# Last norm and residual sum: from a phase of their own into the last two chunks of the layers

## The edit

The fourth block is dropped, and with it the meeting of all engines and the clearing of semaphores ahead of it. Its work goes into the slots of chunks (6, 0) and (6, 1), one chunk of tokens at a time: `outputs_at` says that slot (6, 0, k=2) finishes chunks 0 and 1, slot (6, 0, k=3) chunk 2 and slot (6, 1, k=3) chunk 3. In each of these slots the new code stands last on every engine. The transposes go to PSUM that the tiles no longer use: chunks 0 and 1 to the two banks of `pj`, 2 and 3 to those of `tb`. The stores are written behind SP's last slot, and ahead of SP's waits on seven load semaphores which used to end the block.

```diff
+            out_bank = [bank[:, r * BANK:(r + 1) * BANK] for bank in (pj, tb) for r in range(2)]
...
+            l_full, normed3, out_made, stored = (sem2(x) for x in ("l_full", "normed3", "out_made", "stored"))
+            stats3, power3, apply3, _, _ = group_norm("ln3", sb)
...
+            LAST_TILE = NT * DEPTH - 1 + COUNT0
+            LAST_CHUNKS = (DEPTH - 1) * NCH + COUNT0
+
+            def outputs_at(l, c, k):
+
+                if isinstance(l, int) and l == DEPTH:
+                    return {(0, 2): (0, 1), (0, 3): (2,), (1, 3): (3,)}.get((c, k), ())
+                return ()
...
                     run_slots(sp, chunk)
+                    for n in range(NT // 4):
+                        sp.wait_ge(out_made, n + 1)
+                        rows = slice(4 * n, 4 * n + 4)
+                        sp.dma_start(out[:, n * BANK:(n + 1) * BANK, :].rearrange("a (n p) c -> p (a n) c", p=P),
+                                     xin[:, rows, :]).then_inc(stored, 16)
+                    sp.wait_ge(stored, 16 * (NT // 4))
                     for q, count in ((consts_loaded, CONSTS), *((q, DEPTH) for q in w_loaded),
...
+                            for m in outputs_at(l, c, k):
+                                power3(g, m)
...
+                    def out_stats(m):
+                        v.wait_ge(l_full, m + 1)
+                        stats3(v, m, tiles_of(out_bank[m]))
+
+                    def out_rows(m):
+                        apply3(v, m, yrow_tiles(m), tiles_of(out_bank[m])).then_inc(normed3, 1)
+                        v.wait_ge(normed3, m + 1)
+                        rows = slice(4 * m, 4 * m + 4)
+                        v.tensor_tensor(xin[:, rows, :], xin[:, rows, :], yrow[:, rows, :], ALU.add).then_inc(out_made, 1)
...
+                            for m in outputs_at(l, c, k):
+                                out_stats(m)
+                            for m in outputs_at(l, c, k):
+                                out_rows(m)
...
+                    def turn_out(m):
+                        pe.wait_ge(y_made, chunk_done(LAST_CHUNKS + m))
+                        pe.wait_ge(*((v_made, done(LAST_TILE)) if m < 2 else (turn_taken[1], done(LAST_TILE))))
+                        for k in range(4):
+                            t = 4 * m + k
+                            last = pe.transpose(out_bank[m][:, k * P:(k + 1) * P], Y[:, 1 + t * P:1 + (t + 1) * P], ident[:])
+                        last.then_inc(l_full, 1)
...
+                            for m in outputs_at(l, c, k):
+                                turn_out(m)
...
-            clear_semaphores(ctx)
-
-
-        with ExitStack() as ctx:
...
```

## The program it belongs to

```python
x = x + _layernorm(_L0_attn_ref(_layernorm(x)))
x = x + _layernorm(_L0_ffn_ref(_layernorm(x)))      # the change concerns the outer norm and + of this line

# _L0_ffn_ref, six times:
x = attn_layer(shift_tokens(x), Wqkv[i], q_scale[i], k_scale[i], Wo[i]) + x   # windows of 32, 16 heads of 64
x = ffn_layer(shift_tokens(x), ln_g[i], ln_b[i], W1[i], b1[i], W2[i], b2[i]) + x  # norm, W1, gelu gate, W2
```

## Baseline

| | us |
|---|---|
| median of three runs | 2352.11 (2350.71 to 2353.52) |
| the profiled execution's own time | 2354.17 |
| its span in the trace | 2350.0 |
| PE busy | 2163.6 (92% of the span) |
| DVE busy | 2005.9 (85%) |
| ACT busy | 1742.3 (74%) |
| POOL busy | 1135.5 (48%) |

### Its profile

One profiled execution on the slowest core, in us unless ns is written; L12 is line 12 of the kernel. 1 busy time (PEld: TensorE's weight loads), 2 busy tenths in 40 slices (PEclk: granted clock), 3 DMA queues, 4 the chain that ended last, 5 costly groups with the idle time before them and its releaser, 6 DMA issues. The chain is left out here.

```text
span 2350.0 us, 54287 instructions
## 1 busy us (share of the span) xinstructions
PE 2163.6 (92%) x21396; PEld 1330.1 (57%) x21396; DVE 2005.9 (85%) x2768; ACT 1742.3 (74%) x2070; POOL 1135.5 (48%) x507
## 2 busy tenths in 40 slices
PE   5899999995699999999999999999999999999994
PEld 2333332323366666666666666666666666666662
DVE  6579899704799999999999999999999999999984
ACT  2345565693588888888888888888888888888872
POOL 1000000002666666666666666666656666666640
PEclk7789999997899999999999999999999999999998
DMA  5200000002011111101111111111111101111000
GB/s 140 57 12 13 11 12 6 1 1 88 19 38 37 28 46 54 39 28 36 57 37 41 34 46 46 37 38 33 51 46 37 38 28 54 48 35 41 28 29 27
DMA packets 54852, 87.97 MB, mean 37 GB/s; under 512 B 16265, under 2 KB 37575, under 8 KB 54599
## 3 DMA queue, kind: packets, MB, share of 16 engines
q1 hardware_dynamic: 54599, 84.46, 12.9%
HBM read 29.51 MB, written 4.19 MB: 14 GB/s over the span
## 5 line engine op out<-in xcount | busy, mean ns | idle before, releaser
L968 POOL TENSOR_TENSOR prod_s<-qk_n,tab 128x1024 f32<-128x1024 f32 x192 | 456.1, 2376 | 538.8 <-DVE qk_n L1103 538.8
L1363 PE MATMUL pj<-wqkv_sb,xs 128*128 128x512 f32 x1152 | 562.3, 611 | 14.0 <-ACT xs L1230 7.2
L1052 POOL TENSOR_TENSOR rnorm<-ssum,minus_half 128x32 f32<-128x32 f32 x96 | 521.9, 5436 | 32.8 <-DVE ssum L1097 29.2
L524 ACT ACTIVATE probs<-st 128x1024 f32<-128x1024 f32 (+3 forms) x320 | 272.6, 894 | 207.3 <-PE st L612 104.7
L453 DVE TENSOR_REDUCE mpart<-sc 128x1 f32<-128x512 f32 (+3 forms) x640 | 347.5, 602 | 80.2 <-PE sc L589 51.8
L1363 PEld LDWEIGHTS pj<-wqkv_sb,xs 128*128 128x128 f32 x1152 | 197.5, 191 | 167.0 <-issue 149.9
L1091 DVE TENSOR_REDUCE ssum<-squares 128x16 f32<-128x1024 f32 x192 | 228.5, 1210 | 36.2 <-ACT squares L1241 34.6
L1117 DVE TENSOR_TENSOR prod_c<-prod_c,prod_s 128x1024 f32<-128x1024 f32 x192 | 234.6, 1222 | 3.3
L1110 DVE TENSOR_TENSOR prod_c<-qk_n,tab 128x1024 f32<-128x1024 f32 x192 | 233.1, 1214 | 0.1
L1255 ACT ACTIVATE qbd<-tb 64x1024 f32<-64x1024 f32 x192 | 195.2, 1017 | 50.5 <-PE tb L1372 49.4
L1391 PEld LDWEIGHTS sb<-kt,qbd 128*64 128x64 f32 x6144 | 205.1, 145 | 46.6 <-issue 46.6
(11 more groups left out here) (133 smaller groups left out, 3832.7 us busy)
## 6 DMA issues: line engine op xcount, KB each, us to landing
v_odd<-v_even SPq DMA_DIRECT2D x96, 384.0 KB, 3.5
v_odd<-v_even SPq DMA_DIRECT2D x96, 128.0 KB, 3.4
wqkv_sb<-in_L_ffn_Wqkv_dram SPq DMA_DIRECT2D x18, 512.0 KB, 3.7
q_rows<-q_parts SPq DMA_DIRECT2D x48, 96.0 KB
k_rows<-k_parts SPq DMA_DIRECT2D x12, 384.0 KB
wo_sb<-in_L_ffn_Wo_dram SPq DMA_DIRECT2D x6, 512.0 KB, 4.1
rot<-const_rot_dram SPq DMA_DIRECT2D x1, 2048.0 KB, 9.1
w_sb<-in_L_ffn_W_dram SPq DMA_DIRECT2D x6, 341.0 KB
```

The lines of the kernel that those rows point to most:

```text
L524: a.activation(probs[n % 2][:, 2 * r:2 * r + 2, off:BANK], st_bank[r][:, :, off:BANK], ACT.Exp, scale=float(DK) ** -0.5).then_inc(exp_done ...
L968: eng.tensor_tensor(dst[:, :, ::-1, :], src, table.broadcast_to([P, HEADS, 2, DIM_HEAD // 2]), ALU.mult).then_inc(sin_done[p], 1)
L1052: g.tensor_tensor(rnorm[:].rearrange("p k h -> p (k h)"), ssum[:].rearrange("p k h -> p (k h)"), minus_half[:, 0:2 * HEADS], ALU.pow).then ...
L1363: last = pe.matmul(pj[:, r * BANK:(r + 1) * BANK], xs[s][:], wqkv_sb[:, cols], start=True, stop=True)
```

## Expected

The program's end was taken to bound it: DVE awaiting PE, a serial last FFN, then the last block. -9.81 + 5.55 + 0.46 + 0.2 = -3.6 us, giving a median of 2348.5, range 2345.9 to 2351.7.

## Measured

About level: a run takes 0.24% less time than it did.

The changed kernel takes 2347.35 us (median of 20 executions, 2342.8 to 2351.5), the kernel before, with as many, 2352.64. The ratio is 0.9976 with a 95% interval of 0.9969 to 0.9982, so 5.6 us faster, 4.2 to 7.3 (0.18% to 0.31%). Forecast were 3.6.

A forecast was written before the change was run, and what follows sets the result against it.

The forecast's parts named there:

- The likeliest band: Whole kernel: a change of at most 4.7 us (0.2%) either way, given a chance of 0.74.
- The step that failed: Whole execution: the profiled time falls from 2354.17 to 2350.6, the full -3.6 us sum, with no term outside the span.
- Removed behind the last `Y`: From the last Y to DVE's last sum: 15.41 us shrinks to 5.60 for chunk 3 alone, 9.81 us gained.
- Chunks 0 and 1: Behind W2 of chunk 2: their transposes start late, so DVE's 7.50 us delays the last tile's Z by 5.55 us.
- Rival (d): Chunks 0 and 1 do hide in DVE's 10.69 idle us: -8.8 us, 2343.3; chance 0.04.
- The clock at `ffn_turn`: Last FFN: PE's longer pause lowers the clock, so ffn_turn takes 1.12 us instead of 0.66, costing 0.46 us.
- The wait of the last FFN's first `hid`: Last FFN: chunk 2's DVE work fits ahead of hid, which still waits about 1 us for PE; no cost.
- SP's seven waits: Program end on SP: seven long-fulfilled semaphore waits behind the wait for the stores, taken as 0.2 us.
- The first features: Last FFN: first feature stays slow at 3.64 us, the next at full clock with 1.94; no added cost.
- rival (b): Last FFN: clock returns one feature later, second W1 pair 3.64 us for 1.94; -1.9 us, 2350.2; chance 0.17.
- Rival (c): Last FFN: clock stays low to the end and the kernel is slower, +2.8 us, 2354.9; chance 0.04.
- (a): Last FFN: clock returns sooner, before ffn_turn_back; -4.7 us, 2347.4, or -5.2, 2346.9 if ffn_turn stays fast; chance 0.15.

The follow-up runs named there:

- e9_bpad: Kernel before plus 30 useless semaphore increments behind the last work of PE, POOL and DVE and ahead of SP's store waits; 2352.24 us, ratio 0.9996.
- e1_early: Changed kernel with PE's eight transposes of chunks 0 and 1 moved from behind W2 of chunk 2 to behind the last tile's turn_probs; 2339.5 us, ratio 0.9944.
- e4_clear: Changed kernel with the clearing of the layers' semaphores put back, behind everything; 2347.89 us, ratio 0.9983.
- e5_short: Changed kernel with chunk 3 alone put back into a block of its own behind the layers, without clearing; 2347.38 us, ratio 0.9981.
- e8_pad: Changed kernel plus 30 useless semaphore increments behind each engine's last work, on SP ahead of the stores; 2349.13 us, ratio 0.9983.
- e3_block: Kernel before, last norm still its own block, but sharing the layers' semaphores and PSUM, so nothing is cleared between; 2353.62 us, ratio 1.0004.
- e6_best: e1_early plus 12 and 24 idle identity transposes in PE's pauses, and DVE's chunk 2 scaling and sum behind the last hid; 2339.14 us, ratio 0.9940.

## Afterwards

### Why the prediction was right or wrong

**The time and the forecast size.** 2347.35 lies in the range, and the direction was right. The size was not: 5.3 us between the medians, 5.6 by the ratio, for 3.6, which lies outside the ratio's interval. The likeliest band, within 0.2%, had 0.74 and did not come by the median ratio; faster by over 0.2% had 0.24 and did, though the interval's near end, 0.18%, still lies within the band. Some of the nearness of 2347.35 to 2348.5 is luck: two terms that the sum did not have, 2.35 us less outside the span and 1.6 us more for a slow `feature`, pull opposite ways.

**The step that failed.** It is the one that made the sum into a time: the profiled execution was to go "from 2354.17 to 2350.6", the 4.17 us outside the span carried over unseen. The runs show 1.83 there. These 2.35 us are a side effect: in e9_bpad they go from the kernel before without any of its work moved. Why they go stays open. What is left for the inside of the span is 2.9 us by the medians (5.29 less 2.35) or 3.3 by the ratio, an estimate, since of the 20 executions of before beside the changed kernel only the times are on record. The 67 others have a median span of 2349.4 for 2345.5 here, 3.9 us, but were timed with other runs. With starts of the same `hid` up to 9.8 us apart, neither tests a forecast of 3.6 to better than about a microsecond; the pieces below do.

**Removed behind the last `Y`.** Forecast 15.41 to 5.60, measured 5.48: 9.93 gained for 9.81. PE started 0.06 us after `Y`, for 0.15.

**Chunks 0 and 1.** Forecast 5.55 of delay at `Z`, measured 17.09 - 11.43 = 5.66, with DVE's work directly ahead. Of this 0.17 is not the change: W2 already started 6.93 us after `hid`, for 6.76. From the first transpose (2304.80) to `Z` (2312.28) it is 7.48 us for the 7.50 added up. e1_early shows that it is PE's written order: it goes when the eight transposes move. Rival (d) was the better kernel, but not this one.

**The clock at `ffn_turn`.** Forecast 0.46, measured 0.45. **The wait of the last FFN's first `hid`.** Forecast about 1 us on PE, measured 1.37. **SP's seven waits.** 0.2 forecast, next to nothing measured: 2.73 us from last sum to span's end for 2.70.

**The first features.** In the profiled execution rival (b) is what happened: 3.53 for 1.94, 1.59 us. This is a second step that missed there: the clock's slow stretch was to keep its length. With 0.09 more in the first `feature` (3.73 for 3.64) the end is 9.93 - 5.66 - 0.45 - 1.59 - 0.09 = 2.1 us shorter, not 3.8. e4_clear, with the same work in the same order, has it at 1.94. Counted from `hid` to the last sum it takes 45.67 us, before 49.53: 3.86 us gained for the 3.80 that the sum gives without SP. e5_short and e8_pad have it at 3.56 and 3.52, so of four kernels with this order, one profile each, three were slow and one fast. That suggests that the forecast's 0.17 was too little for that case. By the Trainium skill, "TensorE: Matmul & The Clock Gate", Part 1, the monitor runs freely against the program; the two outcomes for the same instructions agree with that.

**Rival (c)** did not occur in any profile, and **(a)** only where transposes were added.

### What to carry to other kernels

Work moved into an engine's idle time lies there only if what feeds it comes early enough: look at where the feeding engine's instructions stand in its own order, not at the length of the gap. A gap on TensorE is not free either; in e1_early useful work in it gave back 1.5 us of clock beside the 5.5 us of delay. Subtract the span from the time for both kernels before crediting a few microseconds to a mechanism, and measure a change at the program's end from the last unchanged instruction.

### What the runs showed of the hardware

With identical instructions ahead of it, the same instruction starts up to 9.8 us apart in twelve profiles (2291.17 to 2300.96), nearly twice what the change gave in all. The time outside the span is near 4.2 us in all executions of before and e3_block (3.97 to 4.64) and near 1.8 in most of the others, and 30 increments without use on each of four engines were enough to go from 4.07 to 1.79; eight executions, seven of them of the two padded kernels, lie between, at 2.44 to 3.26. In the kernel before, instruction packets arrive 1.5 and 3.75 us behind the span's end. Forty and twenty transposes of the identity held TensorE's granted clock at 1.00 (the 2.4 GHz level) over two pauses in which it otherwise fell to 0.50, and in e6_best 12 and 24 did too: both turns took 0.66 us and all three `feature` 1.94.
